# Causal attention on eight cores: the running maximum of the scores read from their SBUF copy, and a score bank freed by the copy alone

## The chip, the cores and the metric

The kernel runs on all 8 cores of one Trainium2 chip, each on its own share of the batch. The time is the device time of the slowest core, in microseconds (us). The cores don't talk to each other. Shorter is better.

## What is computed

One transformer layer: layer norm, causal attention with 4 heads of 256, output projection, residual, layer norm, and a two-layer feed-forward part without a nonlinearity, residual. Each core has 2 sequences of 2048 tokens of width 1024. The change is in the attention itself, which the reference states as

```python
aw = jnp.einsum('bhqd,bhkd->bhqk', q, k)
causal = jnp.tril(jnp.ones((s, s), bool))
aw = jnp.where(causal, aw, jnp.finfo(aw.dtype).min)
p = jax.nn.softmax(aw, axis=-1)
attn = jnp.einsum('bhqk,bhkd->bhqd', p, v)
```

The memory term beside it (`A_mem`) is made in the stage before.

## The kernel before

The kernel has four stages, each a block in which every engine has its own instruction stream, written out in order by a function: weights and statistics; projection to q, k, v; attention; output projection, layer norm and feed-forward. Products are made from bf16 pairs (a high and a low part), three matmuls for each product.

**Tiles.** Attention goes over 32 blocks `n` of 512 queries (2 sequences, 4 heads, 4 blocks each, the last queries first). A block has 16, 12, 8 or 4 tiles of 128 keys x 512 queries, so a head has 40 tiles and a core 320. The scores lie transposed: keys on partitions, queries along the row. The last four tiles of a block lie on the causal diagonal; there only columns from `c0` on are worked on, so these tiles are 512, 384, 256 and 128 wide.

**Steps.** All streams count the same steps `s` and work in them on tiles of different age, in this order within a step:

- TensorE (`attn_tensor`): the transposes of a block's maxima (L966, three steps after the block's last tile), the scores of tile `s` into bank `pb[g % 3]` (L984, 12 matmuls with those below), the broadcast of the column maxima (L999), the broadcast of the reciprocal denominators (L1008, one step after the block's last product with v), the product of tile `s - 24` with v (L1026), and for a block's last tile the sums for the denominator (L1039).
- ScalarE (`attn_scalar`): copies of a finished block's output (L873), the copy of scores `s - 1` from PSUM into the ring `sring` of 28 tiles (L881), exp of tile `s - 21` to bf16 and in place to f32 (L888, L890), the bf16 copy of the mixed output (L898).
- VectorE (`attn_vector`): reciprocal and gate (L906, L910), scaling (L919), subtraction of the maximum from tile `s - 21` (L925), the running maximum with tile `s - 1` (L936 for a block's first tile, else L939), a block's reduction (L947), the low bf16 part of exp for tile `s - 22` (L953).
- GpSimd (`attn_gpsimd`): the running sum with tile `s - 21` (L1055, L1058), the addition of the memory term (L1066) and the low part of the mixed output (L1074). GpSimd reads and writes SBUF alone.

Engines are ordered among themselves by semaphores: `pe_s` counts finished score tiles, `act_s` their copies, `dve_mx` the maxima, `dve_sub` the subtractions, `act_p` the exps, `dve_pl` the low parts. Three PSUM banks serve the scores, so scores of tile `g` have to wait until tile `g - 3` is no longer needed. The L966 transposes wait on `dve_mx` in any case, L1026 on `dve_pl`, L999 on the reduction, L1008 on L910.

Of the kernel before, what the change touches and what calls it, by code (L numbers as in the profile page):

```python
# [26 lines left out]
def _build_nc():  # L27
# [47 lines left out]
    def sem(n):  # L75
        return es.enter_context(nc.semaphore(n))
# [17 lines left out]
    pb = [es.enter_context(nc.psum_tensor(f"pb{i}", [128, 512], F32))  # L94
          for i in range(8)]
# [71 lines left out]
    act_s = sem("act_s")  # L167
    dve_mx = sem("dve_mx")
# [621 lines left out]
    def block_at(g):  # L790

        return LAST.index(g) if g in LAST else -1

    def col0(g):
        n, i = TILES[g]
        return 128 * max(0, i - 12 + 4 * (n % 4))

    def sl(g, c0):
        return sring[:, g % RING * 512 + c0:g % RING * 512 + 512]

    def pl(g, hl, c0):
        o = g % PRING * 1024 + hl * 512
        return pring[:, o + c0:o + 512]
# [96 lines left out]
    def attn_vector(e):  # L900
        for s in range(STEPS):
            n = block_at(s - 25)
            if n >= 0:
                h = n // 4 % 4
                e.wait_ge(pe_den, n + 1)
                e.reciprocal(dcol[:, 0:4], pb[6][:, 0:4]).then_inc(dve_rd, 1)  # L906
                e.wait_ge(dve_rd, n + 1)
                if n >= 1:
                    e.wait_ge(pe_rb, n)
                e.tensor_scalar(dcol[:, 4:8], dcol[:, 0:4],  # L910
                                gt[:, H + h:H + h + 1], None, op0=OP.mult
                                ).then_inc(dve_rc, 1)
            n = block_at(s - 26)
            if n >= 0:
                e.wait_ge(pe_rb, n + 1)
                for c in range(2):
                    k = 2 * (n % 2) + c
                    e.wait_ge(act_pv, 2 * n + c + 1)
                    e.tensor_tensor(mixf[k][:], mixf[k][:], pb[6][:],  # L919
                                    op=OP.mult).then_inc(dve_div, 1)  # L920
            g = s - LU
            if 0 <= g < NG:
                n, c0 = TILES[g][0], col0(g)
                e.wait_ge(pe_mb, n + 1)
                e.tensor_tensor(sl(g, c0), sl(g, c0),  # L925
                                pb[(3, 7)[n % 2]][:, c0:512],
                                op=OP.subtract).then_inc(dve_sub, 1)
            g = s - 1
            if 0 <= g < NG:
                (n, i), c0 = TILES[g], col0(g)  # L930
                mx = mxr[n % 2]
                e.wait_ge(act_s, g + 1)
                if i == 0:
                    if n >= 2:
                        e.wait_ge(pe_t, n - 1)
                    e.tensor_copy(mx[:], pb[g % 3][:]).then_inc(dve_mx, 1)  # L936
                else:
                    e.wait_ge(dve_mx, g)
                    e.tensor_tensor(mx[:, c0:512], pb[g % 3][:, c0:512],  # L939
                                    mx[:, c0:512], op=OP.max  # L940
                                    ).then_inc(dve_mx, 1)
            n = block_at(s - 3)
            if n >= 0:
                e.wait_ge(pe_t, n + 1)
                if n >= 2:
                    e.wait_ge(pe_mb, n - 1)
                e.reduce_max(mcol[n % 2][:], pb[6][:].rearrange(  # L947
                    "p (a k) -> p a k", a=4), axis=AX.X).then_inc(dve_red, 1)
            g = s - LL
            if 0 <= g < NG:  # L950
                c0 = col0(g)
                e.wait_ge(act_p, g + 1)
                e.tensor_tensor(pl(g, 1, c0), sl(g, c0), pl(g, 0, c0),  # L953
                                op=OP.subtract).then_inc(dve_pl, 1)

    def attn_tensor(e):
        for s in range(STEPS):
# [12 lines left out]
            g = s  # L970
            if g < NG:
                n, i = TILES[g]
                hh, J, c0 = n // 4, 3 - n % 4, col0(g)
                reg = (ra, rb)[hh % 2]
                if g % 40 == 0:
                    e.wait_ge(ld_qk[hh % 2], 64 * (hh // 2 + 1))
                if g >= 3:
                    e.wait_ge(dve_mx, g - 2)
                diag = i >= 4 * J
                for c in range(2):  # L980
                    for p in range(3):
                        ko = 8192 + c * 4096 + (p // 2) * 2048 + i * 128
                        qo = c * 4096 + (p % 2) * 2048 + J * 512
                        inst = e.matmul(  # L984
                            pb[g % 3][:, c0:512], reg[:, ko:ko + 128],
                            reg[:, qo + c0:qo + 512],
                            start=(c == 0 and p == 0),
                            stop=(c == 1 and p == 2 and not diag))
                if diag:
                    inst = e.matmul(pb[g % 3][:, c0:c0 + 128], idnb[:],  # L990
                                    cmb[:], start=False, stop=True)
                inst.then_inc(pe_s, 1)
# [20 lines left out]
            g = s - LV  # L1013
# [64 lines left out]
    with nc.Block() as block:  # L1078
        block.sync(attn_sync)
        block.scalar(attn_scalar)  # L1080
        block.vector(attn_vector)
        block.tensor(attn_tensor)
        block.gpsimd(attn_gpsimd)
# [290 lines left out]
```

## Time and profile before

| | |
|---|---|
| median of 3 runs | 3260.18 us (3253.32 to 3715.29) |
| profiled execution | 3251.3 us; its slowest core's span 3249.8 us |
| spans of the 8 cores | 3232.8 to 3249.8 us, granted clock 0.959 to 0.965 |
| busy share of the span | PE 93%, DVE 53%, ACT 31%, POOL 29% |
| attention | about 1624 to 2504 us of the span |

PE is TensorE, DVE VectorE, ACT ScalarE, POOL GpSimd; PEld is the loading of weights into TensorE. The rows are from the slowest core, core 6. A timeline row gives the start, the time taken, the engine, the source line, the operation, what it writes and reads with shapes, and in brackets how long the engine had been idle before it and who ended that. Instructions in succession on one engine overlap a little at their edges: one of 0.68 us is followed by the next after about 0.60 us.

### The profile page before, as it was taken

How to read it: one execution, taken by the hardware profiler on the slowest of the kernel's cores; microseconds unless marked ns; L12 is line 12 of the kernel's file. 1: busy time of each engine (PE TensorE's matmuls, PEld its weight loads, DVE VectorE, ACT ScalarE, POOL GpSimd, SP SyncE). 2: the span in 40 equal slices, each digit the busy share in tenths (PEclk: the TensorE clock that was granted, in tenths of full speed). 3: DMA queues.
4: the chain of work that ended last, by engine and by line, in shares of the span. 5: the costliest groups of instructions: out<-in, count | busy, mean ns of one | idle time of the engine just before them, and what ended most of it. 6: DMA issues, size and time to landing. Idle time of an engine off the chain costs nothing. (4 is left out here: it accounts for less than half of the span.)

```text
span 3249.8 us, 44730 instructions; the slowest of 8 cores (3232.8 to 3249.8 us)
## 1 busy us (share of the span) xinstructions
PE 3007.4 (93%) x14576; PEld 1445.6 (44%) x14576; DVE 1708.1 (53%) x2534; ACT 1001.7 (31%) x1828; POOL 945.3 (29%) x996
## 2 busy tenths in 40 slices
PE   7788919999999999999999999999997999999998
PEld 3333404444444444444455555555554444444443
DVE  5467806364453636445167777777775323323342
ACT  3233402122121212112156666666664101001110
POOL 0000011112112111211236566655666322122230
PEclk9899959999999999999999999999998999999999
DMA  8868842222313223111442233223324222222101
GB/s 226 172 219 263 282 63 74 76 89 64 98 62 88 75 75 88 58 64 61 133 134 88 79 118 117 79 80 116 121 76 137 74 77 76 72 75 72 49 17 42
DMA packets 111830, 327.13 MB, mean 101 GB/s; under 512 B 22000, under 2 KB 23280, under 8 KB 105200
## 3 DMA queue, kind: packets, MB, share of 16 engines
q1 hardware_dynamic: 82320, 231.93, 24.2%
q0 software_dynamic: 29280, 92.33, 8.3%
q8 instruction: 120, 1.97, 0.3%
q14 instruction: 110, 0.90, 0.1%
HBM read 215.12 MB, written 109.08 MB: 100 GB/s over the span
## 5 line engine op out<-in xcount | busy, mean ns | idle before, releaser
L714 PE MATMUL pb<-ln,ra 128*128 128x512 bf16 x2560 | 642.4, 380 | 70.4 <-PEq L514 70.4
L643 DVE TENSOR_TENSOR qst<-pb,qst 128x512 bf16<-128x512 f32 x192 | 132.7, 691 | 597.2 <-ACT qst L597 400.5
L714 PEld LDWEIGHTS pb<-ln,ra 128*128 128x128 bf16 x2560 | 251.0, 98 | 385.1 <-issue 92.3
L1058 POOL TENSOR_TENSOR psr<-psr,sring 128x512 f32<-128x512 f32 (+3 forms) x288 | 335.5, 1165 | 252.7 <-ACT sring L890 245.8
L467 PE MATMUL pb<-w2hl,w1hl 128*128 128x512 bf16 x1536 | 343.4, 387 | 66.5 <-DVE w2hl L386 66.5
L1259 PE MATMUL pb<-ln,rb 128*128 128x512 bf16 x1536 | 335.8, 381 | 6.0 <-DVE ln L1211 6.0
L714 PE MATMUL pb<-rb,ln 128*128 128x512 bf16 x1536 | 332.8, 379 | 0.0
L597 ACT CAST qst<-pb 128x512 bf16<-128x512 f32 x192 | 112.3, 585 | 692.1 <-PE pb L714 692.1
L740 POOL DMA_DIRECT2D qk_s<-qst x128 | 86.5, 676 | 728.7 <-DVE qst L643 728.7
L953 DVE TENSOR_TENSOR pring<-sring,pring 128x512 bf16<-128x512 f32 (+1 forms) x320 | 269.2, 841 | 7.3 <-ACT sring L890 7.2
L467 PEld LDWEIGHTS pb<-w2hl,w1hl 128*128 128x128 bf16 x1536 | 152.3, 99 | 257.2 <-issue 83.8
L939 DVE TENSOR_TENSOR mxr<-pb,mxr 128x512 f32<-128x512 f32 (+3 forms) x288 | 171.9, 597 | 148.3 <-ACT sring L881 144.8
L1259 PEld LDWEIGHTS pb<-ln,rb 128*128 128x128 bf16 x1536 | 150.9, 98 | 190.8 <-issue 11.7
L888 ACT ACTIVATE pring<-sring 128x512 bf16<-128x512 f32 (+1 forms) x320 | 181.3, 566 | 172.7 <-DVE sring L925 153.1
L714 PEld LDWEIGHTS pb<-rb,ln 128*128 128x128 bf16 x1536 | 150.3, 98 | 181.2
L984 PE MATMUL pb<-ra 128*128 128x512 bf16 (+2 forms) x960 | 207.6, 357 | 10.3 <-PEq L755 7.3
L1026 PE MATMUL pb<-pring,rb 128*128 128x512 bf16 (+2 forms) x960 | 208.6, 357 | 4.1 <-DVE pring L953 4.1
L984 PE MATMUL pb<-rb 128*128 128x512 bf16 (+2 forms) x960 | 207.9, 354 | 3.6 <-DVE mxr L939 3.6
L1026 PE MATMUL pb<-pring,ra 128*128 128x512 bf16 (+2 forms) x960 | 208.4, 354 | 0.0
L714 PE MATMUL pb<-ln,rb 128*128 128x512 bf16 x512 | 194.0, 379 | 0.0
L881 ACT COPY sring<-pb 128x512 f32<-128x512 f32 (+1 forms) x320 | 163.9, 513 | 91.6 <-PE pb L984 56.9
L1184 DVE SCALAR_TENSOR_TENSOR outb<-pb,beT,x 128x512 f32<-128x512 f32 x64 | 47.8, 750 | 272.8 <-PE pb L1259 272.8
(115 smaller groups left out, 3764.7 us busy)
## 6 DMA issues: line engine op xcount, KB each, us to landing
w1f<-w SPq DMA_DIRECT2D x64, 512.0 KB, 5.2
qk_s<-qst POOLq DMA_DIRECT2D x128, 256.0 KB, 2.5
w2f<-w2t SPq DMA_DIRECT2D x64, 256.0 KB, 4.7
xnat<-x SPq DMA_DIRECT2D x32, 512.0 KB, 4.9
xT<-xt SPq DMA_DIRECT2D x64, 256.0 KB, 4.0
am_s<-amb POOLq DMA_DIRECT2D x64, 256.0 KB, 3.7
v_s<-qst POOLq DMA_DIRECT2D x128, 128.0 KB, 2.4
ra<-qk_s SPq DMA_DIRECT2D x16, 1024.0 KB, 9.2
```

What stands on the lines that cost most here:

```text
L467: inst = e.matmul(pb[it][:], a_, b_, start=(c == 0 and p == 0), stop=(c == NI - 1 and p == 2))
L597: e.copy(qst[T % 4][:, 0:512], pb[T % 4][:]).then_inc(act_hi, 1)
L643: e.tensor_tensor(qst[T % 4][:, 512:1024], pb[T % 4][:], qst[T % 4][:, 0:512], op=OP.subtract).then_inc(dve_lo, 1)
L714: inst = e.matmul(pb[T % 4][:], st_, mv_, start=(c == 0 and p == 0), stop=(c == NCH - 1 and p == 2))
L881: e.copy(sl(g, c0), pb[g % 3][:, c0:512]).then_inc(act_s, 1)
L888: e.activation(pl(g, 0, c0), sl(g, c0), AF.Exp).then_inc(act_ph, 1)
L939: e.tensor_tensor(mx[:, c0:512], pb[g % 3][:, c0:512], mx[:, c0:512], op=OP.max).then_inc(dve_mx, 1)
L953: e.tensor_tensor(pl(g, 1, c0), sl(g, c0), pl(g, 0, c0), op=OP.subtract).then_inc(dve_pl, 1)
L984: inst = e.matmul(pb[g % 3][:, c0:512], reg[:, ko:ko + 128], reg[:, qo + c0:qo + 512], start=(c == 0 and p == 0), stop=(c == 1 and p == 2 ...
L1026: inst = e.matmul(pb[4 + c][:, c0:512], reg[:, vo:vo + 128], pl(g, p % 2, c0), start=(i == 0 and p == 0), stop=(g == LAST[n] and p == 2))
L1058: e.tensor_tensor(ps[:, c0:512], ps[:, c0:512], sl(g, c0), op=OP.add).then_inc(pool_sum, 1)
L1259: inst = e.matmul(bank[:], rb[:, so:so + 128], ln2[:, mo:mo + 512], start=(c == 0 and p == 0), stop=(c == NCH - 1 and p == 2))
```

## The change

The maximum takes its new scores from `sring`, where ScalarE has put them, and no longer from the PSUM bank. As VectorE then reads no score bank, TensorE may write a bank again once ScalarE's copy is made. `sl(g, c0)` is tile `g`'s place in `sring` from column `c0` on. No instruction is added, removed or moved on any engine.

```diff
@@ attn_vector
                 if i == 0:
                     if n >= 2:
                         e.wait_ge(pe_t, n - 1)
-                    e.tensor_copy(mx[:], pb[g % 3][:]).then_inc(dve_mx, 1)
+                    e.tensor_copy(mx[:], sl(g, 0)).then_inc(dve_mx, 1)
                 else:
                     e.wait_ge(dve_mx, g)
-                    e.tensor_tensor(mx[:, c0:512], pb[g % 3][:, c0:512],
+                    e.tensor_tensor(mx[:, c0:512], sl(g, c0),
                                     mx[:, c0:512], op=OP.max
                                     ).then_inc(dve_mx, 1)
@@ attn_tensor
                 if g >= 3:
-                    e.wait_ge(dve_mx, g - 2)
+                    e.wait_ge(act_s, g - 2)
```

## Rows read from the trace of the kernel before

**Rows 1.** Busy time by stretch of the attention stage, with granted clock
```profile
core 6: us, PE busy (x) PEld busy (x) DVE busy (x) ACT busy (x) POOL busy (x), PEclk, DMA share, GB/s
1660.00:1817.00 157.00, 154.45 (x905) 87.53 (x904) 123.85 (x209) 98.52 (x202) 92.85 (x79) 0.98 0.28 95
1830.00:2451.00 621.00, 604.40 (x3538) 344.12 (x3537) 481.11 (x811) 382.71 (x787) 376.91 (x323) 0.98 0.28 96
```
**Rows 2.** Waits of TensorE, 1600 to 2520: total us, times, longest
```profile
PE pb L1008 <- DVE dcol L910: 16.0, 11, 1.7
...
PE pb L984 <- DVE mxr L939: 6.3, 7, 1.1
PE pb L1039 <- POOL psr L1058: 4.3, 2, 2.5
PE pb L1026 <- DVE pring L953: 4.1, 4, 2.3
```
**Rows 3.** VectorE, shapes apart: count, busy us, mean ns, idle before and its releaser
```profile
L953 DVE TENSOR_TENSOR pring<-sring,pring 128x512 bf16<-128x512 f32 x224 | 215.9, 964 | 3.7 <-ACT sring L890 3.5
L925 DVE TENSOR_TENSOR sring<-sring,pb 128x512 f32<-128x512 f32 x224 | 151.4, 676 | 0.0
L939 DVE TENSOR_TENSOR mxr<-pb,mxr 128x512 f32<-128x512 f32 x192 | 131.6, 685 | 89.9 <-ACT sring L881 87.3
...
L936 DVE COPY mxr<-pb 128x512 f32<-128x512 f32 x32 | 22.0, 689 | 25.1 <-ACT sring L881 24.4
```
**Rows 4.** GpSimd in the same stretch, shapes apart
```profile
L1058 POOL TENSOR_TENSOR psr<-psr,sring 128x512 f32<-128x512 f32 x192 | 257.1, 1339 | 191.1 <-ACT sring L890 187.4 <-POOL psr L1058 0.4
L1066 POOL TENSOR_TENSOR mixf<-mixf,amr 128x512 f32<-128x512 f32 x62 | 91.3, 1493 | 1.7 <-DVE mixf L919 1.7
L1074 POOL TENSOR_TENSOR mixhl<-mixf,mixhl 128x512 bf16<-128x512 f32 x62 | 79.1, 1295 | 0.0
```
**Rows 5.** Timeline of VectorE where a new head begins
```profile
1764.91 0.88 DVE L910 TENSOR_SCALAR dcol<-dcol,gt 128x4 f32<-128x4 f32 x1 [0.18 <-DVE dcol L906]
...
1766.30 0.68 DVE L939 TENSOR_TENSOR mxr<-pb,mxr 128x512 f32<-128x512 f32 x1
1766.90 1.64 DVE L953 TENSOR_TENSOR pring<-sring,pring 128x512 bf16<-128x512 f32 x1
...
1772.17 0.56 DVE L939 TENSOR_TENSOR mxr<-pb,mxr 128x384 f32<-128x384 f32 x1
1772.65 1.01 DVE L953 TENSOR_TENSOR pring<-sring,pring 128x512 bf16<-128x512 f32 x1
```
**Rows 6.** Timeline of GpSimd in that place
```profile
1765.73 2.27 POOL L1074 TENSOR_TENSOR mixhl<-mixf,mixhl 128x512 bf16<-128x512 f32 x2
1767.96 1.71 POOL L1058 TENSOR_TENSOR psr<-psr,sring 128x512 f32<-128x512 f32 x1
1771.84 1.27 POOL L1058 TENSOR_TENSOR psr<-psr,sring 128x512 f32<-128x512 f32 x1 [2.17 <-ACT sring L890]
1773.07 2.94 POOL L1066 TENSOR_TENSOR mixf<-mixf,amr 128x512 f32<-128x512 f32 x2
```
**Rows 7.** Timeline of VectorE a little later in the same head
```profile
1777.21 0.42 DVE L939 TENSOR_TENSOR mxr<-pb,mxr 128x256 f32<-128x256 f32 x1 [2.96 <-ACT sring L881]
...
1783.92 0.68 DVE L947 TENSOR_REDUCE mcol<-pb 128x4 f32<-128x512 f32 x1
```
**Rows 8.** Timeline of TensorE: the broadcast that needs that reduction, and what follows
```profile
1784.88 1.13 PE L999 MATMUL pb<-idnf,mcol 128*128 128x128 f32 x8
1785.85 1.46 PE L1026 MATMUL pb<-pring,rb 128*128 128x512 bf16 x6
1787.14 1.46 PE L984 MATMUL pb<-rb 128*128 128x512 bf16 x6
```
**Rows 9.** The same two instructions one head later: VectorE, then TensorE
```profile
1891.39 0.67 DVE L947 TENSOR_REDUCE mcol<-pb 128x4 f32<-128x512 f32 x1
...
1892.31 1.13 PE L999 MATMUL pb<-idnf,mcol 128*128 128x128 f32 x8
```

## The prediction

> **What bounds the kernel now.** I read the busy time by stretch first. In the two long stretches of attention that I take, TensorE is busy 154.5 of 157.0 and 604.4 of 621.0 us, VectorE 123.9 and 481.1, so 79% and 77%, ScalarE 63% and 62%, GpSimd 59% and 61% [rows 1]. The stage runs at TensorE's pace, and a change to the other engines counts only where it makes TensorE wait. The list of TensorE's waits comes next: 16.0 us for VectorE's reciprocal chain at L1008, 6.3 us in 7 waits at L984 for the maximum (the one that the change removes), 4.3 us at L1039 and 4.1 us at L1026 [rows 2]. These are 30.7 us together, 0.9% of 3251.3. So whatever the change frees, the gain is below 31 us. This excludes a gain of over 2% (65 us), about what a measurement of this kernel can tell from no change.
>
> **What the instructions cost now.** The groups by shape show something else. L925 and L939 each read one operand from PSUM and one from SBUF and take 676 and 685 ns on the mean, no more than the 0.67 to 0.69 of single ones. L953 reads both operands from SBUF and has a mean of 964 ns [rows 3]. The timelines show why. The L953 at 1766.90 takes 1.64 us. GpSimd's pair of L1074 runs from 1765.73 to 1768.00; halved, its first ends at about 1766.87 and its second at 1768.00, and L953 ends at 1768.54, that is 0.54 us after the second. It didn't get in between, as it came while the second was starting. The L1058 behind it takes 1.71 us instead of 1.27 [rows 5, 6]. Likewise the L953 at 1772.65 ends at 1773.66, 0.55 us after the L1058 of 1771.84 to 1773.11. So where VectorE has two SBUF operands and GpSimd reads SBUF, one waits for the other's whole instruction: VectorE ends some 0.54 us after GpSimd, and a GpSimd instruction behind it loses some 0.44 us. Even L910, on four columns, takes 0.88 us with such a neighbour [rows 5].
>
> The change puts the maximum into this class: 288 L939 and 32 L936. The Trainium skill says the same ("SBUF — State Buffer", section "Who interferes with whom"): a VectorE instruction with two SBUF inputs contends with a GpSimd instruction that reads SBUF, and the second to start fully blocks. By that rule alone L939 changes class and L925 doesn't, as the trace has it for L953 against L925. By it the sum would be that of the walk below, and not zero.
>
> **The change part by part.**
>
> *The maximum's own time, undisturbed.* No row has this instruction from SBUF. The nearest are L953 undisturbed, 0.67 to 0.68, and L939 now, 0.69: bounds from -0.02 to +0 us each, so I take nothing. The Trainium skill ("VectorE: DVE Perf Modes", the section on the TRN2 errata) gives SBUF sources a fixed part of 58 cycles against 120 from PSUM. By that each maximum would be 62 cycles at 0.96 GHz, an estimate of 65 ns, shorter, and the sum on VectorE 21 us smaller; the rows of L953 and L939 show no such difference. L936, a copy, has no near row from SBUF. It can't cost less than nothing nor, undisturbed, more than its 0.69, so 32 of them save between 0 and 22 us of VectorE's time, and with a place among GpSimd's work they can lose as much as the maxima do. I take zero.
>
> *The maximum's waits for GpSimd.* The nearest price is L953's excess, 964 - 676 = 288 ns. On 192 full-width maxima that is 55 us of VectorE's time, and with the 96 narrower ones at about half of it, 14 more: some 70 us over the stage. VectorE idles about 22% of 778 us, 170 us, so on the average there is room, and 112 us of that idle time is exactly that of L936 and L939 waiting for ScalarE's copy [rows 3]. In a long block's steady run GpSimd's sum starts after the exps, and the maximum and L953 have been done by then. The waits bunch where GpSimd has L1066 or L1074 beside its sums (124 instructions of 1.3 to 1.5 us, [rows 4]), above all where a head begins.
>
> *A walk through one such place*, with the two rules above (VectorE 0.54 after GpSimd, GpSimd 0.44 late). The maximum at 1766.30 meets the first L1074 and ends about 1767.4; the second L1074 ends 0.43 late, and L953 with it. The narrow maximum at 1772.17, now behind a late subtraction, meets L1058, which also is late and ends about 1773.55; L953 behind it then finds the first L1066 (which lost 0.3 to the maximum) and ends about 1775.65 instead of 1773.66: VectorE is 2.0 us late [rows 5, 6]. The idle 2.96 us before 1777.21 take up all but about 0.6 of it, as that idle time is ScalarE's, held by GpSimd's L1066 [rows 7]. Then the maximum of 128 columns, the next block's L936 and the L953s between them meet L1058 and two L1074 in turn, one collision each more than before, and VectorE is about 2.8 us late at the reduction L947, due to end at 1784.60. TensorE's broadcast L999 starts at 1784.88, 0.28 us behind it [rows 7, 8]. So it waits 2.8 - 0.3 = 2.5 us. One head later the same pair stands 107.4 us on, with the reduction's end 0.25 us ahead of L999 [rows 9]: a period of the kernel, seven times in all. **+17.5 us**, bounds 0 (the instructions fall between each other) and 7 x 5 = 35.
>
> *The reciprocal chain.* L1008 waits for L910, 11 times now [rows 2]; L910 stands behind the L953 of the step before. At the other 24 block ends a late VectorE shows here at once. A wait of GpSimd's 1.27 us at most gives the bound of 30 us; where VectorE now waits for TensorE there is cover. I take 0.3 us each: **+7 us**, bounds 0 and 30.
>
> *TensorE's wait at L984.* The wait for the maximum goes, up to 6.3 us. But the product with v that follows 1.3 us later waits on the L953 right behind that maximum, so some of it shows up there. I take **-3 us**, bounds -6.3 and 0. The copies come early enough: each L939 of today starts only after its copy. What is queued behind the wait on `act_s` is the same as behind the old one, TensorE's whole stream.
>
> *ScalarE.* Its L898 waits for GpSimd's L1066, and the score copy stands behind it. L1066 late by 0.4 us makes the copy as late; that is in the walk.
>
> **Sum.** 3251.3 (the profiled execution; 3249.8 of it is the span) + 17.5 + 7 - 3 = 3272.8, say 3273 us, +0.7%. The profiled execution is 9 us under the median of the runs shown.
>
> **The rivals.**
>
> *All is absorbed.* VectorE's delays find idle time, and only the L984 wait goes: 3251.3 - 6.3 = 3245 to 3251. For it speaks the 22% of idle time, against it the 0.28 us at L999 and the eleven waits at L1008, where there is no room. The point that decides: VectorE less than 0.3 us late at the reduction of a head's first short step. Chance 0.30. It is the case on the other side, a little faster than before.
>
> *VectorE and GpSimd exclude each other most of the time.* For one step of full width: two VectorE instructions that need the pair, 2 x 0.54, and one of GpSimd, 1.27, are 2.35 us, beside a TensorE step of 12 matmuls, where six full-width ones lie 1.29 us ahead of the next six, so 2.6 us [rows 8]; per block come GpSimd's four others, 5.3 us. On a mean of 10 tiles a block that is 2.35 + 0.53 = 2.9 us at full width, more than TensorE's 2.6, and a little less with the narrow tiles. If the two then alternate badly, all of the 70 us reach TensorE: 3321. If only half does beyond the walk's places, 3300. Against it: GpSimd waits 187 us for exps [rows 4], so it isn't short of time. Chance 0.09 above 3316, and 0.16 for 3290 to 3316.
>
> *The bank is what matters.* Freed earlier, TensorE runs ahead and gives VectorE's chains more slack: at most all of rows 2, 3251.3 - 30.7 = 3221. Against: the stalls at L1008 don't hang on banks. Chance 0.04.
>
> **How the numbers follow.** My forecast, 3255 to 3290, has 0.41. Its own bounds and the neighbours' give the range: 3243 to 3308, leaving out the earlier bank (0.04), part of the absorbed case and what lies above 3308 (about 0.12). Over 2% faster is excluded by the waits that there are, 0.01; over 2% slower is the pair's exclusion in full, 0.09; within 2%: 0.90.
>
> **What would show it.** In the profile after: L939's full-width mean near 0.95 us, not 0.685 (if it stays, the whole argument falls); L925's unchanged; L1058's mean above 1.34, as it loses 0.44 to more neighbours; no more wait of L984 for L939, at most one for ScalarE's L881; a new wait of L999 for L947 of some 2.5 us, seven times; L1008's wait above 16 us; VectorE's busy share of the long stretch from 77% to about 86%. If L999 doesn't wait, my walk is wrong at the idle time before 1777.21; if TensorE waits all over the long blocks, the second rival holds.

## The result, and the profile after

| | before | changed |
|---|---|---|
| median | 3264.59 us (6 runs) | 3338.47 us (6 runs) |
| lowest | 3253.32 us | 3283.75 us |
| ratio, first comparison | | 1.0094, interval 1.0066 to 1.0122 |
| ratio, second comparison (`again`) | | 1.0107, interval 1.0067 to 1.0146 |

The changed kernel is about 1% slower, some 31 us. The medians above mix in executions in which some cores had a lower clock throughout, which the ratios leave out, and as the first profiled execution was such a one, the rows below are from that of `again` (3286.18 us, slowest core 7 with 3284.6 us).

TensorE's waits, against [rows 2]:

```profile
PE pb L1008 <- DVE dcol L910: 21.8, 11, 2.5
PE pb L999 <- DVE mcol L947: 17.5, 14, 2.3
...
PE pb L1026 <- DVE pring L953: 5.0, 5, 2.3
PE pb L1039 <- POOL psr L1058: 4.3, 2, 2.5
PE pb L984 <- ACT sring L881: 0.7, 1, 0.7
```

L999, which didn't wait for the reduction before, waits 17.5 us; L1008's waits grew from 16.0 to 21.8 us; L984's fell from 6.3 to 0.7 us. These five come to 49.3 us, 18.6 more than the 30.7 of before.

VectorE and GpSimd, shapes apart, against [rows 3, 4]:

```profile
L953 DVE TENSOR_TENSOR pring<-sring,pring 128x512 bf16<-128x512 f32 x224 | 236.3, 1055 | 3.7 <-ACT sring L890 3.5
L939 DVE TENSOR_TENSOR mxr<-sring,mxr 128x512 f32<-128x512 f32 x192 | 170.2, 887 | 73.7 <-ACT sring L881 72.5
L925 DVE TENSOR_TENSOR sring<-sring,pb 128x512 f32<-128x512 f32 x224 | 151.5, 676 | 0.0
L939 DVE TENSOR_TENSOR mxr<-sring,mxr 128x384 f32<-128x384 f32 x32 | 34.1, 1066 | 9.6 <-ACT sring L881 9.4
...
L936 DVE COPY mxr<-sring 128x512 f32<-128x512 f32 x32 | 19.1, 598 | 16.4 <-ACT sring L881 16.3
```
```profile
L1058 POOL TENSOR_TENSOR psr<-psr,sring 128x512 f32<-128x512 f32 x192 | 262.0, 1364 | 209.0 <-ACT sring L890 206.2 <-POOL psr L1058 0.4
L1066 POOL TENSOR_TENSOR mixf<-mixf,amr 128x512 f32<-128x512 f32 x64 | 104.4, 1650 | 4.6 <-DVE mixf L919 4.6
```

At full width the maximum has gone from 685 to 887 ns on the mean, L953 behind it from 964 to 1055, GpSimd's L1066 from 1493 to 1650. L925, which has one operand in PSUM, stands at 676 as before. The narrow maximum of 384 columns takes more (1066 ns) than the full one: without GpSimd's long operations, in `narrow_after` below, it takes 559 ns. So what it meets in its place, and not its size, sets its price.

The place of the walk, one head's beginning: VectorE, GpSimd and TensorE.

```profile
1774.44 1.35 DVE L939 TENSOR_TENSOR mxr<-sring,mxr 128x384 f32<-128x384 f32 x1
1775.72 1.75 DVE L953 TENSOR_TENSOR pring<-sring,pring 128x512 bf16<-128x512 f32 x1
...
1779.80 0.43 DVE L939 TENSOR_TENSOR mxr<-sring,mxr 128x256 f32<-128x256 f32 x1 [1.74 <-ACT sring L881]
...
1781.35 0.96 DVE L939 TENSOR_TENSOR mxr<-sring,mxr 128x128 f32<-128x128 f32 x1
...
1788.47 0.68 DVE L947 TENSOR_REDUCE mcol<-pb 128x4 f32<-128x512 f32 x1
```
```profile
1774.11 1.27 POOL L1058 TENSOR_TENSOR psr<-psr,sring 128x512 f32<-128x512 f32 x1 [2.17 <-ACT sring L890]
1775.34 3.26 POOL L1066 TENSOR_TENSOR mixf<-mixf,amr 128x512 f32<-128x512 f32 x2
```
```profile
1785.91 1.46 PE L984 MATMUL pb<-rb 128*128 128x512 bf16 x6
1789.40 1.13 PE L999 MATMUL pb<-idnf,mcol 128*128 128x128 f32 x8 [2.03 <-DVE mcol L947]
```

The narrow maximum at 1774.44 meets L1058 (to 1775.38) and takes 1.35 us where it took 0.56 [rows 5]; L953 behind it ends at 1777.47, half a microsecond after the first of the two L1066 (about 1776.97, half of the pair's time). The idle time before the next maximum is 1.74 us now, 2.96 before [rows 7]. The maximum of 128 columns takes 0.96 us, and the reduction ends at 1789.15, 0.25 us before TensorE, idle for 2.03 us, starts L999.

What a stall does to TensorE behind it is the part that the prediction doesn't have. One head later:

```profile
1897.46 1.46 PE L984 MATMUL pb<-ra 128*128 128x512 bf16 x6
1900.90 1.84 PE L999 MATMUL pb<-idnf,mcol 128*128 128x128 f32 x8 [1.98 <-DVE mcol L947]
1902.54 2.45 PE L1026 MATMUL pb<-pring,ra 128*128 128x512 bf16 x6
1904.82 1.46 PE L984 MATMUL pb<-ra 128*128 128x512 bf16 x6
```

The six matmuls of L1026 take 2.45 instead of 1.46 us, L999 1.84 instead of 1.13. The same happens in the head before this one, behind the wait of 2.46 us at L1008 that ends at 1767.76. The granted clock of the stretches there tells why (columns as in [rows 1]):

```profile
1766.00:1769.00 3.00, 1.24 (x7) 1.27 (x8) 2.82 (x5) 2.14 (x6) 2.75 (x3) 0.83 0.99 283
1769.00:1772.00 3.00, 3.00 (x11) 1.37 (x11) 3.00 (x5) 0.97 (x2) 2.94 (x2) 0.60 0.99 350
1772.00:1776.00 4.00, 4.00 (x26) 2.26 (x24) 3.97 (x7) 2.67 (x5) 1.90 (x2) 1.00 0.65 242
```

TensorE had been idle for 2.46 us, the granted clock is then 0.83 and 0.60 on the mean of the two stretches, so partly the lower of its two levels (1.2 instead of 2.4 GHz), and 1.00 again afterwards. In the kernel before, the same place after a wait of 1.71 us runs at 1.00:

```profile
1763.00:1766.00 3.00, 1.29 (x8) 0.51 (x6) 2.47 (x5) 2.68 (x6) 1.73 (x3) 1.00 0.95 288
1766.00:1769.00 3.00, 3.00 (x19) 1.97 (x20) 3.00 (x4) 1.62 (x3) 3.00 (x3) 1.00 1.06 411
```

It doesn't follow every such wait: the L999 at 1789.40 above still takes 1.13 us. Core 4 of the changed kernel, from 1640 to 2440 us, has eight stretches of 3.4 us at the lower level. Each begins within 1.2 us of the end of a wait of 1.99 to 2.46 us at L1008 or L999; six other waits of 1.98 to 2.45 us have none behind them. One of the eight, behind a wait of 2.31 us that ends at 1886.7:

```profile
1887.10:1890.50 3.40, 3.40 (x13) 1.96 (x13) 3.40 (x5) 1.62 (x3) 0.75 (x2) 0.50 0.00 0
```

The kernel before has no such stretch from 1640 to 2440 us on any core, and no wait there above 1.73 us. Both kernels also have stretches of up to 15 us at a granted clock of 0.81 with no wait right ahead of them (on the two slowest cores, eight in the stage before and seven after), so these aren't what the change adds. Summed over the stage of core 4, in the kernel before and in the changed one:

```profile
1627.00:2498.00 871.00, 826.37 (x4777) 473.86 (x4864) 669.12 (x1120) 532.35 (x1089) 525.26 (x448) 0.98 0.30 104
```
```profile
1615.00:2516.00 901.00, 838.39 (x4777) 477.89 (x4862) 755.99 (x1120) 530.02 (x1089) 552.71 (x448) 0.97 0.29 101
```

Of the 30 us, 18 are idle time (44.6 to 62.6) and 12 are the same 4777 matmuls taking longer (826.4 to 838.4). Eight stretches of 3.4 us at half clock are about 13.6 us of work lost, an estimate from those rows, and so account for the 12.

### The profile page after: what moved, and what is told of

Read it like the earlier page. It is cut to its first block and busy times, and to the rows that moved or that the text cites. A ratio compares the mean times of both kernels' runs of the same rounds, so it can differ in the third digit from the quotient of the medians.

```text
span 3381.1 us, 44730 instructions; the slowest of 8 cores (3338.1 to 3381.1 us)
## 1 busy us (share of the span) xinstructions
PE 3131.2 (93%) x14576; PEld 1473.9 (44%) x14576; DVE 1795.6 (53%) x2534; ACT 1000.3 (30%) x1828; POOL 972.5 (29%) x996
## 5 line engine op out<-in xcount | busy, mean ns | idle before, releaser
L714 PE MATMUL pb<-ln,ra 128*128 128x512 bf16 x2560 | 672.8, 394 | 72.6 <-PEq L514 72.6
L467 PE MATMUL pb<-w2hl,w1hl 128*128 128x512 bf16 x1536 | 412.3, 443 | 50.8 <-DVE w2hl L386 50.8
L1058 POOL TENSOR_TENSOR psr<-psr,sring 128x512 f32<-128x512 f32 (+3 forms) x288 | 344.9, 1198 | 259.8 <-ACT sring L890 256.3
L714 PE MATMUL pb<-rb,ln 128*128 128x512 bf16 x1536 | 345.6, 390 | 0.0
L1259 PE MATMUL pb<-ln,rb 128*128 128x512 bf16 x1536 | 335.8, 382 | 6.0 <-DVE ln L1211 6.0
L467 PEld LDWEIGHTS pb<-w2hl,w1hl 128*128 128x128 bf16 x1536 | 168.6, 110 | 293.9 <-issue 292.1
L939 DVE TENSOR_TENSOR mxr<-sring,mxr 128x512 f32<-128x512 f32 (+3 forms) x288 | 241.0, 837 | 103.6 <-ACT sring L881 101.9
L953 DVE TENSOR_TENSOR pring<-sring,pring 128x512 bf16<-128x512 f32 (+1 forms) x320 | 290.8, 909 | 7.3 <-ACT sring L890 7.2
L888 ACT ACTIVATE pring<-sring 128x512 bf16<-128x512 f32 (+1 forms) x320 | 181.3, 567 | 234.0 <-DVE sring L925 214.3
L1259 PEld LDWEIGHTS pb<-ln,rb 128*128 128x128 bf16 x1536 | 150.7, 98 | 190.9 <-issue 11.7
L1026 PE MATMUL pb<-pring,rb 128*128 128x512 bf16 (+2 forms) x960 | 211.5, 361 | 4.2 <-DVE pring L953 4.1
L984 PE MATMUL pb<-ra 128*128 128x512 bf16 (+2 forms) x960 | 205.7, 355 | 9.4 <-PEq L755 7.3
L984 PE MATMUL pb<-rb 128*128 128x512 bf16 (+2 forms) x960 | 206.2, 352 | 0.7 <-ACT sring L881 0.7
L1026 PE MATMUL pb<-pring,ra 128*128 128x512 bf16 (+2 forms) x960 | 206.2, 352 | 0.6 <-DVE pring L953 0.4
L714 PE MATMUL pb<-ln,rb 128*128 128x512 bf16 x512 | 201.2, 393 | 0.0
L925 DVE TENSOR_TENSOR sring<-sring,pb 128x512 f32<-128x512 f32 (+1 forms) x320 | 190.8, 596 | 0.0
```

The lines of the kernel that those rows point to most:

```text
L467: inst = e.matmul(pb[it][:], a_, b_, start=(c == 0 and p == 0), stop=(c == NI - 1 and p == 2))
L714: inst = e.matmul(pb[T % 4][:], st_, mv_, start=(c == 0 and p == 0), stop=(c == NCH - 1 and p == 2))
L888: e.activation(pl(g, 0, c0), sl(g, c0), AF.Exp).then_inc(act_ph, 1)
L925: e.tensor_tensor(sl(g, c0), sl(g, c0), pb[(3, 7)[n % 2]][:, c0:512], op=OP.subtract).then_inc(dve_sub, 1)
L939: e.tensor_tensor(mx[:, c0:512], sl(g, c0), mx[:, c0:512], op=OP.max).then_inc(dve_mx, 1)
L953: e.tensor_tensor(pl(g, 1, c0), sl(g, c0), pl(g, 0, c0), op=OP.subtract).then_inc(dve_pl, 1)
```

## The experiments

The theory: the maximum with two SBUF operands and GpSimd's work on SBUF hold each other up; the few such meetings where a head begins reach TensorE. The rivals: an SBUF source is dear in itself; the other wait (TensorE running ahead) is what costs; the loss is spread over all maxima, VectorE being too slow for the stage.

**`again`**: the changed kernel once more.

> The changed kernel itself, for an undisturbed profile. In the first profile TensorE's idle time of the attention stage grew by only about 19 us (L999 waits 18 us in 14 waits, L1008 21 instead of 16 us, L984 2 instead of 6.5 us), while the ratio 1.0094 is about 30 us. Theory 1 (only the waits count): the stage is 19 us longer on cores with the clock of before and the ratio comes out at 1.006 to 1.008. Theory 2 (something else as well, such as the granted clock in the stage): about 30 us again, with waits of 19 us and the rest in matmuls at the lower clock level.

Measured: 1.0107 (1.0067 to 1.0146); TensorE's waits as above. The interval alone reaches into the range of theory 1; the sums of core 4 above, with 12 us of slower matmuls beside 18 us of idle time, decide for theory 2.

**`keep_wait`**: the source alone.

```diff
                 if g >= 3:
-                    e.wait_ge(act_s, g - 2)
+                    e.wait_ge(dve_mx, g - 2)
```

> Only the maximum's source is changed; TensorE still waits on dve_mx for a score bank. If the loss is the source (collisions with GpSimd), the time is that of the changed kernel plus what the freed bank gives back: TensorE waits about 6 to 12 us at L984, L999 still waits 2 us seven times, ratio 1.009 to 1.013. If the other wait is what costs (TensorE runs ahead and crowds the others), the time falls back to the kernel before, 0.998 to 1.002.

Measured: 1.0095 (1.006 to 1.013), and

```profile
PE pb L1008 <- DVE dcol L910: 20.5, 11, 2.4
PE pb L999 <- DVE mcol L947: 16.6, 14, 2.0
...
PE pb L984 <- DVE mxr L939: 4.1, 4, 1.3
```

The source alone makes the loss, as far as these intervals can tell. The waits at L984 are 4.1 us, less than the 6 to 12 that I expected; the earlier bank takes them away and gives no time that shows.

**`narrow_before`, `narrow_after`**: both kernels with the running sum and the addition of the memory term made on 16 columns only. The rest of these two is left out, so their results aren't those of the layer.

```diff
-                    e.tensor_tensor(ps[:, c0:512], ps[:, c0:512], sl(g, c0),
-                                    op=OP.add).then_inc(pool_sum, 1)
+                    e.tensor_tensor(ps[:, c0:c0 + 16], ps[:, c0:c0 + 16],
+                                    sl(g, c0)[:, 0:16],
+                                    op=OP.add).then_inc(pool_sum, 1)
...
-                    e.tensor_tensor(mixf[k][:], mixf[k][:],
-                                    amr[n % 2][:, c * 512:c * 512 + 512],
+                    e.tensor_tensor(mixf[k][:, 0:16], mixf[k][:, 0:16],
+                                    amr[n % 2][:, c * 512:c * 512 + 16],
```

> The kernel before with GpSimd's running sum (L1058) and its addition of the memory term (L1066) on 16 columns only; the rest of these two is left out. This takes GpSimd's long SBUF reads away. L953 at full width falls from 964 ns to about 0.72 us on the mean, and most waits at L1008 go: ratio 0.993 to 0.998. It is the base for the next run.

> The changed kernel with the same two GpSimd operations on 16 columns only. If the collisions with GpSimd are the cause, the changed kernel is then no slower than narrow_before: L939 at full width 0.68 to 0.73 us instead of 0.885, no 2 us waits at L999, and the time within 0.2% of narrow_before, perhaps a little faster by the freed bank. If an SBUF source is dear in itself, L939 stays near 0.88 us and the 0.9% stay between the two.

Measured: `narrow_before` 0.9894 (0.9849 to 0.9938), `narrow_after` 0.9926 (0.9897 to 0.9954). `narrow_before` gains more than I expected (0.993 to 0.998), and the two are 0.3% apart where I expected 0.2% at most; the intervals overlap. L1074 is left at full width in both, so some meetings remain. The maximum and L953 in `narrow_after`:

```profile
L953 DVE TENSOR_TENSOR pring<-sring,pring 128x512 bf16<-128x512 f32 x224 | 168.2, 751 | 1.6 <-ACT sring L890 1.6
L925 DVE TENSOR_TENSOR sring<-sring,pb 128x512 f32<-128x512 f32 x224 | 152.0, 678 | 0.0
L939 DVE TENSOR_TENSOR mxr<-sring,mxr 128x512 f32<-128x512 f32 x192 | 135.9, 708 | 125.4 <-ACT sring L881 123.6
...
L936 DVE COPY mxr<-sring 128x512 f32<-128x512 f32 x32 | 13.4, 420 | 26.2 <-ACT sring L881 26.2
```

With GpSimd mostly out of the way the maximum from SBUF takes 708 ns, beside 690 from PSUM in `narrow_before`. There is no wait at L999, and L1008 waits 3.7 us in all. So the source is not dear in itself; GpSimd's work beside it makes it so. `narrow_before` is 1.1% faster than the kernel before, and its TensorE waits 3.4 us at L1008 instead of 16.0. Part of that is the meetings of L953 and L910 with GpSimd, which were in it all along; but the edit also makes GpSimd itself faster, and with it ScalarE's L898 and the copies behind it, and these runs don't tell the two apart.

The remaining 0.3% isn't in the waits. In the profiled executions the slowest cores take 3217.9 and 3226.9 us, and TensorE's waits for VectorE and GpSimd there are 4.9 and 4.5 us. What differs is the number of stretches of 15.1 us at a granted clock of 0.81 in the stage, with no wait ahead of them: ten and thirteen. One of them, in `narrow_before` on core 4:

```profile
1813.20:1828.30 15.10, 15.01 (x58) 6.27 (x58) 8.57 (x15) 6.22 (x15) 3.30 (x6) 0.81 0.32 120
```

Three more at 0.81 are some 8.6 us, an estimate from that row (15.1 x 0.19 each), beside the 9 us between the two. Why one has more of them isn't shown.

**`ring_inside`, `ring_outside`**: the source changed for tiles 24 to 31 of each head alone, and for all but these. The wait for a bank is that of before.

```diff
                 mx = mxr[n % 2]
+                s_in = (sl(g, c0) if 24 <= g % 40 < 32
+                        else pb[g % 3][:, c0:512])
...
-                    e.tensor_copy(mx[:], pb[g % 3][:]).then_inc(dve_mx, 1)
+                    e.tensor_copy(mx[:], s_in).then_inc(dve_mx, 1)
...
-                    e.tensor_tensor(mx[:, c0:512], pb[g % 3][:, c0:512],
+                    e.tensor_tensor(mx[:, c0:512], s_in,
```

> The kernel before, with the maximum taken from sring only for tiles 24 to 31 of each head's 40 (64 of 320), the bank's release unchanged. By the walk the loss is made by a few collisions where a head begins, so these 64 alone bring most of it: the broadcast of the maxima waits about 2 us for the reduction in seven places, the chain of reciprocals about 21 us, ratio 1.006 to 1.011. If the loss is spread over all 320 maxima (VectorE and GpSimd exclude each other everywhere), this run shows a fifth of it: 1.001 to 1.003.

> The reverse: sring for the other 256 maxima, PSUM for tiles 24 to 31 of each head. By the walk the waits of the broadcast vanish or fall below 0.5 us each, and the ratio is 0.999 to 1.003 although VectorE's mean for the maxima from sring stays near 0.85 us at full width. If the loss is spread, 1.006 to 1.009.

Measured: `ring_inside` 1.0086 (1.0054 to 1.0118), `ring_outside` 1.0026 (0.9982 to 1.007). TensorE's waits, first `ring_inside`, then `ring_outside` (lines are two higher, L1001 is the L999 of before and L1010 its L1008):

```profile
PE pb L1010 <- DVE dcol L910: 16.6, 11, 1.8
PE pb L1001 <- DVE mcol L949: 13.5, 7, 2.0
PE pb L986 <- DVE mxr L941: 8.7, 8, 1.4
```
```profile
PE pb L1010 <- DVE dcol L910: 21.4, 11, 2.5
...
PE pb L986 <- DVE mxr L941: 5.8, 5, 1.6
...
PE pb L1001 <- DVE mcol L949: 2.4, 7, 0.4
```

A fifth of the maxima makes most of the loss; the other four fifths, slowed nearly as much on the mean (872 ns at full width), make 0.3%, which the ratio can't tell from nothing, though the waits below are real. The two waits come apart: the seven of some 2 us at the broadcast belong to the tiles inside, the growth of the reciprocal's waits from 16 to 21.4 us to those outside. I had expected the latter in `ring_inside` too.

**`bcast_late`**: the changed kernel, the broadcast one step later for the block that waits.

```diff
-    BCAST = [max(LAST[n] + 4, LAST[n - 2] + LU + 1 if n >= 2 else 0)
+    BCAST = [max(LAST[n] + 4 + (n % 4 == 1), LAST[n - 2] + LU + 1 if n >= 2 else 0)
```

> The changed kernel, with TensorE's broadcast of the maxima (L999) one step later for the second block of each head, the one that waits about 2.3 us for its reduction seven times. In the undisturbed profile of the changed kernel TensorE's matmuls of 512 columns are 427 ns apart instead of 216 for some 2 us right behind such a wait, in some heads. If those waits and what follows them are the loss, 7 x 2.3 = 16 us and some 10 us of slow matmuls go: ratio 0.998 to 1.003. If VectorE is simply too slow for the stage, the wait only moves to the next place that hangs on it (L1026 or L1008) and 1.006 to 1.011 stays.

Measured: 1.0079 (1.0032 to 1.0126), above the range for the theory and inside that for a VectorE that is too slow. The waits of core 4:

```profile
PE pb L1008 <- DVE dcol L910: 21.6, 11, 2.5
PE pb L1026 <- DVE pring L953: 8.2, 16, 2.3
...
PE pb L999 <- DVE mcol L947: 6.4, 14, 0.7
...
PE pb L984 <- ACT sring L881: 3.1, 4, 1.0
```

The long waits at L999 are gone: on this core they were 18.1 us in `again` and are 6.4. But L1026 waits 8.2 us instead of 4.4, L984 3.1 instead of 1.4 and L1008 21.6 instead of 20.9, so about half of the 11.7 us is kept. The stage on this core is 890 us, between the 871 of before and the 901 of the changed kernel, so 11 of the 30 us are back. Neither expectation holds in full: the long waits and what follows them are a part of the loss, and part of VectorE's lateness lands on the next instruction that needs it. The ratio says less than this core does, as the slowest cores of the profiled execution, 0 and 1, spent some 159 us at a granted clock of 0.81, which the others didn't.

**`gate_before`, `gate_after`**: the reciprocal goes through PSUM, so that L910 reads no tensor from SBUF but the gate, one number per partition.

```diff
-                e.reciprocal(dcol[:, 0:4], pb[6][:, 0:4]).then_inc(dve_rd, 1)
+                e.reciprocal(pb[6][:, 4:8], pb[6][:, 0:4]).then_inc(dve_rd, 1)
...
-                e.tensor_scalar(dcol[:, 4:8], dcol[:, 0:4],
+                e.tensor_scalar(dcol[:, 4:8], pb[6][:, 4:8],
```

> The kernel before, with the reciprocal of L906 written to PSUM and read from there by L910, so that L910 has no SBUF tensor input. In the kernel before L910 takes 0.88 us instead of 0.23 where GpSimd runs a sum beside it, and L1008 waits 1.71 us behind it once a head. If an SBUF input is what lets GpSimd hold L910 up, its longest falls to about 0.25 us, L1008's wait to about 1.0 us in those seven places, and the ratio to 0.996 to 0.999. If L910 is held by something else (the reciprocal ahead of it, its writes to SBUF), its longest stays 0.88 us and the ratio 1.000.

> The same edit on the changed kernel. L1008's seven waits of 2.45 us fall by the same 0.65 us, where L910 is the one held up; if most of their growth from 1.71 to 2.45 us comes from the maximum ahead of L910, they stay above 1.7 us. L999's 2 to 2.3 us stay. Ratio 1.004 to 1.008.

Measured: `gate_before` 0.9974 (0.9962 to 0.9985), so a little faster than both kernels of this case. Its L910, shortest, median and longest in ns, and TensorE's waits on core 5:

```profile
L910 DVE TENSOR_SCALAR dcol<-pb,gt x32: 220/220/223, 1694.8 to 2482.3; 128x4 f32<-128x4 f32 x32
```
```profile
PE pb L1008 <- DVE dcol L910: 10.8, 11, 1.1
...
PE pb L1026 <- DVE pring L953: 4.2, 4, 2.3
PE pb L984 <- DVE mxr L939: 1.1, 4, 0.4
```

L910's longest was 881 ns before. Not one of 32 is held up any more. Even the waits at L984 that the change set out to remove fall: from 6.3 us to 1.1 on this core, and to 3.4 or 3.5 on cores 1, 3 and 7. `gate_after` is 1.0106 (1.0082 to 1.013), outside what I expected and no better than the changed kernel: L1008 waits 15.9 us instead of 21.8, but L1026 10.2 instead of 5.0, L984 5.2 instead of 0.7 and L999 19.1 instead of 17.5. So 5.9 us are saved at L1008 and 11.3 added at the three others; why these come to more isn't shown. The longest wait at L1008 is 1.8 us there and 1.1 in `gate_before`: with L910 free it grows by about as much as from 1.71 to 2.46 with L910 held, so this growth isn't L910's.

## Why the prediction was right, and where its steps were off

The forecast was 3273 us against 3251.3, +0.7%; measured is +0.94% (0.66 to 1.22), inside the range and of the forecast's sign. The cause is the one forecast, and two of the steps to the sum were off: the reciprocal chain and the price of a stall.

- *Bounds and ceiling.* That the stage runs at TensorE's pace and that no gain above 30.7 us was to be had holds.
- *The two classes of VectorE instructions.* Shown: 685 to 887 ns for the full-width maximum (forecast near 0.95 us, 887 is less), L925 unchanged at 676, and 708 ns without GpSimd's long operations. The rule of the Trainium skill that was weighed there ("SBUF — State Buffer", section "Who interferes with whom") agrees with these numbers. The two fixed parts that the Trainium skill gives for SBUF and PSUM sources ("VectorE: DVE Perf Modes", the section on the TRN2 errata) would have made the maximum 65 ns shorter, an estimate. The undisturbed ones from SBUF take 0.68 to 0.69 us, as from PSUM, so here the measurement decides against them.
- *L936.* I took zero between -22 us and more. Undisturbed it takes 411 to 428 ns instead of 690, the mean with disturbance is 598, so 3 us in all, off the path.
- *The walk, +17.5 us.* Measured 17.5 us at L999, of which seven waits of 2.0 to 2.3 us at the place forecast, 14.6 us together, and seven of about 0.4 us at another, which the walk doesn't have. That the two come to just 17.5 is luck. In its first head VectorE's lateness gave TensorE a wait of 2.03 us, not 2.5. `ring_inside` shows that these tiles make it, with 13.5 us in just seven waits.
- *The reciprocal chain, +7 us.* The size was near (+5.8), the mechanism was not, so this too is luck. I spread 0.3 us over 24 other block ends. Instead the number of waits stayed 11, and those once a head grew from 1.71 to 2.46 us. The rows show GpSimd's pair of L1066 there taking 3.39 us where it took 2.96 (below); ScalarE's L898 waits for it, and the score copy, the maximum, L953 and L910 follow in turn. That is 0.43 of the 0.75 us. The rest stood before it: just ahead, ScalarE's exp (L888) waits 2.33 us for the subtraction where it waited 2.03, so VectorE was already 0.3 us later. The path over ScalarE is the one that the prediction named and put at nothing of its own. `gate_before` shows that L910's own collision with GpSimd was a part of the wait before the change too.
- *L984, -3 us.* Measured -5.6. No time came of it that shows: `keep_wait`, which has 4.1 us there, isn't slower than the changed kernel.
- *The sum.* 17.5 + 7 - 3 = 21.5 us were forecast; the waits gave 18.6, and the time lost is some 30. The missing term is TensorE's lower clock behind stalls, 12 us in the stage of core 4. The step that priced a stall at its idle time alone was wrong.
- *Rivals.* Absorption falls with both comparisons, and so does the earlier bank as a gain. Exclusion all over the stage falls with `ring_inside`: a fifth of the maxima would have made 1.001 to 1.003 and makes 1.0086. VectorE's busy share of the long stretch went from 77% to 84% (524.7 of 621 us), forecast about 86%.

GpSimd's pair of L1066 in the kernel before, then in the changed one:

```profile
1758.98 2.96 POOL L1066 TENSOR_TENSOR mixf<-mixf,amr 128x512 f32<-128x512 f32 x2
```
```profile
1760.36 3.39 POOL L1066 TENSOR_TENSOR mixf<-mixf,amr 128x512 f32<-128x512 f32 x2
```

Open: why the slow matmuls follow some stalls and not others, why `narrow_after` has more stretches at 0.81 than `narrow_before`, and whether GpSimd's reads or its writes are what VectorE meets, as the narrowed runs cut both.

## What to carry to other kernels

Before an operand is moved from PSUM to SBUF to free a bank, count VectorE's SBUF operands and look at what GpSimd works on meanwhile: an engine with a fifth of its time idle can still be late at the two or three places a period where it has 0.3 us to spare. So compare the time between producer and consumer at each place, not busy shares; the reverse move, a four-column operand put into PSUM, gained 0.26% in the kernel before and nothing in the changed one. And price a new stall of TensorE above its idle time, since the matmuls behind it can run at half pace: here 12 us came with 18 us of new idle time.

## What the runs showed of the hardware that was not expected

A stall of 2.0 to 2.5 us at TensorE was followed by matmuls at the lower clock in 8 of 14 cases on core 4 (six matmuls in 2.45 instead of 1.46 us at such a place, granted clock 0.50 for 3.4 us), while the stalls of 1.71 us at the same places before were not. A VectorE scalar operation on four columns with its input in SBUF took up to 881 ns beside GpSimd (1149 in the changed kernel), and 220 to 223 ns, all 32 of them, with its input in PSUM. A VectorE copy of 512 f32 columns takes 411 ns from SBUF and about 690 from PSUM, where the maximum shows no difference between the two.
